# Two clearings moved to another place in GpSimd's list, in a kernel of six attentions and two feed-forwards on eight cores

## The chip, the cores and the metric

One Trainium2 chip; the program runs on 8 of its cores. Each core has its own 2 of the 16 batches and all of the weights; the cores exchange nothing. The metric is the device time in microseconds of the slowest core.

## What is computed

The input `x` is 16 batches of 128 tokens by 256 features, with a context `ctx` of the same shape. Four layers follow one another: a cross attention with RMS norms ahead of it and behind it, a cross attention with a layer norm behind it, a block of two attentions with 8-bit rounding and a gated feed-forward, and a block of a cross attention, a masked self attention and a feed-forward. Each attention has 16 heads of 16 features. What matters here is the beginning:

```python
def rmsnorm(x, g):
    return x * jax.lax.rsqrt(jnp.mean(x * x, axis=-1, keepdims=True) + EPS) * g
q_norm = rmsnorm(query, g_q)
c_norm = rmsnorm(context, g_c)
Q, K, V = q_norm @ Wq, c_norm @ Wk, c_norm @ Wv      # then split into 16 heads
attn = softmax(Q K^T * scale + mask)
out = rmsnorm(query + (attn @ V) @ Wo, g_out)
```

The third and fourth attention (indices 2 and 3) round their probabilities and values to whole numbers; only these use the wide value buffers that the change is about.

## The kernel before

Each core works on two batches, called 0 and 1, as two chains of stages that are interleaved by hand. The string `SCHEDULE` (L200 to L260) holds one order of all stages: `0power_ctx` is the stage `power_ctx` of batch 0. `make_order` (L263) turns it into `ORDER`, and each engine's block walks through `ORDER` and issues the stages that it has a step for. So one string sets the order of the instructions on every engine; engines meet only through semaphores, and each engine works through its own list in order. A stage that only one engine knows can be moved in the string without moving anything on the others.

The stages in question, by engine:

- **GpSimd** (L1195 to L1252). `power_ctx` and `power_x` (L1199) raise `var_eps` to the power -1/2 and give `rstd`; the first one waits for VectorE's constants too (`buffers_set`, L1202). `clear` (L1246) sets `v_wide[b]`, 128 partitions by 4608 bf16, to zero, one instruction for each batch, with no wait. `v_split` (L1208 to L1221) splits the float values of a batch into three bf16 parts: cast, subtraction, cast, subtraction (L1215, L1217, L1219, L1221). Its list begins: clear of batch 1, power_ctx 0, clear 0, power_x 0, power_ctx 1, power_x 1, v_split 0, v_split 1.
- **VectorE** (L875 to L1192). Statistics of the context and of x (L939 to L957; `var_eps` of an RMS norm is L954); `ctx_norm` (L963), which multiplies the context by `rstd` and so waits for the first power; `k_keep` (L980) and `v_keep` (L1004), which copy the keys and values out of PSUM; `max` (L1040) and `clamp` (L1051), the maxima of the scores; `late_consts` (L902 to L916), small constants among which `q_bias` (L905), `mask_weight` (L908), `d_inv` (L909), and as the last `d_score` (L916), which signals `late_consts_ready`; `mask_keep` (L1181); `norm` (L1010), the normalisation of x, `z`, which waits for the power of x. Behind `clamp` of the last heads of batch 0 its list is: late_consts, both k_keep of batch 1, mask_keep, norm of batch 1, dve_take of batch 1 (L1025), the four evacuations of batch 0 (L1083).
- **TensorE** (L563 to L778). `ctx_turn` (L570), `norm_turn` (L577), the turns of the context and of the normed context; two products that only keep the engine busy (`rest`, L756); `k` and `q` (L584), `v` (L608); `turn` (L622), the turn of `z`; mask and scores (L647, L667); `flip` (L682), the turn of probabilities; `mask_turn` (L752), which waits for `late_consts_ready`; `values` (L699). From the first probabilities on its list is: flip0 of batch 0, mask_turn, flip1, one busy product, flip2, turn of batch 1, flip3, both q of batch 1, values of batch 0.
- **ScalarE** copies turned tiles out of PSUM with gains (L785, L791, L809) and takes the exponentials (L836), each group of four heads behind its clamp.
- **SyncE** (L532 to L560) issues all transfers in a fixed list: context of batch 0, identity, feature constants, the first key and value weights (L538, `first_loaded`, for which `k` waits), context of batch 1, and so on.

The only reader of `wide_cleared` is VectorE's `v_keep` of the first quantised attention (L989), whose first write into `v_wide` comes at 78.4 us:

```python
def keep_values(t, c, b):
    a = PASSES[t]
    if a.quantised:
        n = QUANTISED.index(a.index)
        dve.wait_ge(v_rounded[b], n + 1)
        if n == 0:
            dve.wait_ge(wide_cleared[b], 1)
```

Of the kernel before, what the change touches and what calls it, by code (L numbers as in the profile page):

```python
# [197 lines left out]


SCHEDULE = """  # L200
1clear 0restof0 0restof0 0ctx_turn 0stats_ctx 0aggr_ctx 0square_ctx 0ctx_keep 0eps_ctx 0power_ctx 0clear 0ctx_norm
0norm_keep 0norm_turn 0restof0 1restof0 0k 1stats_ctx 1aggr_ctx 0stats_x 1ctx_turn 0k_keep0 1square_ctx 0aggr_x
0square_x 0v 1eps_ctx 0eps_x 1stats_x 0power_x 1power_ctx 0norm 0turn 1aggr_x 1square_x 1ctx_norm 0dve_take 0act_take
1norm_turn 0k_keep1 0q0 0v_keep 0consts 0q1 0q_keep0 0mask0 0q_keep1 0mask1 1ctx_keep 0mask2 1norm_keep 0mask3 0score0
0score1 0max0 1k 1eps_x 0clamp0 1power_x 0max1 1v 0v_split 0max2 0max3 0exp0 0clamp1 1v_keep 0clamp2 0clamp3
0late_consts 0exp1 0flip0 1v_split 0exp2 1k_keep0 1mask_turn 0flip1 1k_keep1 1mask_keep 0exp3 1norm 0churn2of0 0flip2
1dve_take 1turn 0first0 0flip3 1act_take 0evac0 0first1 1q0 0first2 1q1 0evac1 1q_keep0 0values0 0first3 0evac2
0values1 1q_keep1 1mask0 0evac3 1mask1 0values2 0denom0 0gather0 0values3 1mask2 0denom1 1mask3 0gather1 1score0
# [1085 lines left out]
```

## Time and profile before

| what | value |
|---|---|
| device time, median of 3 runs | 216.64 us (216.57 to 217.0) |
| device time of the profiled execution | 216.46 us |
| span of its slowest core, from first to last instruction | 214.7 us |
| spans of cores 0 to 7 | 214.7, 207.9, 213.8, 214.2, 212.6, 208.4, 212.6, 214.1 us |
| busy on core 0: TensorE, VectorE, ScalarE, GpSimd | 175.5, 152.3, 110.6, 60.4 us |
| chain that ended last, by engine | TensorE 57%, VectorE 24%, ScalarE 7%, GpSimd 5%, issue 5% |

How to read it: the chain that ended last is followed back from the last instruction, at each step to what released it. The timelines name an instruction's start, its duration, engine, line and tiles, and in square brackets the idle time ahead of it and what ended it; "x2" merges neighbours of one kind. PE is TensorE, DVE is VectorE, ACT is ScalarE, POOL is GpSimd. A duration counts from the issue, so an instruction that is held shows a long one. Two neighbours on one engine can overlap by some tenths of a microsecond in the records. "Time to landing" of a transfer counts from its issue.

### The profile page before, as it was taken

How to read it: one execution, taken by the hardware profiler on the slowest of the kernel's cores; microseconds unless marked ns; L12 is line 12 of the kernel's file. 1: busy time of each engine (PE TensorE's matmuls, PEld its weight loads, DVE VectorE, ACT ScalarE, POOL GpSimd, SP SyncE). 2: the span in 40 equal slices, each digit the busy share in tenths (PEclk: the TensorE clock that was granted, in tenths of full speed). 3: DMA queues.
4: the chain of work that ended last, by engine and by line, in shares of the span. 5: the costliest groups of instructions: out<-in, count | busy, mean ns of one | idle time of the engine just before them, and what ended most of it. 6: DMA issues, size and time to landing. Idle time of an engine off the chain costs nothing.

```text
span 214.7 us, 3690 instructions; the slowest of 8 cores (207.9 to 214.7 us)
## 1 busy us (share of the span) xinstructions
PE 175.5 (82%) x1320; PEld 140.4 (65%) x1320; DVE 152.3 (71%) x426; ACT 110.6 (52%) x374; POOL 60.4 (28%) x80
## 2 busy tenths in 40 slices
PE   3289398899999968476597679999998898778985
PEld 0166286667899647255385479889886666558884
DVE  3845959998735486889979864773789868996310
ACT  3104645836620137985493379005966826983540
POOL 8712600103001132528036055032134202701210
PEclk9999769999855596969858879999999999999999
DMA  4999999995000000000000000000000000000000
GB/s 102 247 243 266 342 328 264 353 277 193 3 0 0 0 2 0 3 0 2 0 5 0 0 2 3 0 0 3 0 0 5 0 0 3 2 0 3 0 24 24
DMA packets 5810, 14.47 MB, mean 67 GB/s; under 512 B 1056, under 2 KB 4128, under 8 KB 4768
## 3 DMA queue, kind: packets, MB, share of 16 engines
q1 hardware_dynamic: 5792, 14.24, 22.6%
q8 instruction: 10, 0.16, 0.3%
q14 instruction: 8, 0.07, 0.1%
HBM read 13.98 MB, written 0.26 MB: 66 GB/s over the span
## 4 chain that ended last, share of the span: by engine, by line
PE 57%; DVE 24%; ACT 7%; POOL 5%; issue 5%; DVEq 0%; POOLq 0%
PE ps L731 10%; PE ps L584 8%; PE ps L746 6%; PE ps L718 6%; PE ps L682 5%; DVE neg_max_raw L1040 5%; PE ps L702 5%; PE ps L667 5%; ACT prob L836 4%; POOL v_wide L1246 3%; PE ps L647 3%; DVE z L1012 2%; DVE probT L1071 2%; PE ps L694 2%; DVE probT L1083 2%
## 5 line engine op out<-in xcount | busy, mean ns | idle before, releaser
L1199 POOL TENSOR_TENSOR rstd<-var_eps,power 128x1 f32<-128x1 f32 x20 | 11.8, 590 | 104.4 <-DVE var_eps L957 71.6
L836 ACT ACTIVATE prob<-ps,neg_max 128x128 f32<-128x128 f32 x128 | 35.0, 401 | 7.8 <-DVE neg_max L1051 7.5
L833 ACT ACTIVATE prob<-ps,neg_max,d_score 128x128 f32<-128x128 f32 x64 | 28.3, 468 | 7.7 <-DVE neg_max L1049 7.7
L1040 DVE TENSOR_REDUCE neg_max_raw<-ps 128x4 f32<-128x512 f32 x40 | 26.5, 684 | 4.7 <-PE ps L667 4.7
L731 PE MATMUL ps<-hT,w 128*128 128x128 f32 x192 | 24.9, 289 | 1.5 <-DVE hT L1023 0.8
L731 PEld LDWEIGHTS ps<-hT,w 128*128 128x128 f32 x192 | 23.8, 203 | 2.5 <-issue 2.3
L1235 POOL TENSOR_TENSOR prob<-prob,prob_scale 128x512 f32<-128x512 f32 x16 | 17.5, 1096 | 23.3 <-DVE prob_scale L1064 23.3
L682 PE MATMUL ps<-ident,prob 128*128 128x128 f32 x128 | 21.8, 308 | 1.7 <-ACT prob L836 1.7
L584 PE MATMUL ps<-hT,weights 128*128 128x128 f32 x128 | 20.2, 310 | 3.1 <-ACT hT L809 1.6
L584 PEld LDWEIGHTS ps<-hT,weights 128*128 128x128 f32 x128 | 18.4, 220 | 5.1 <-issue 4.8
L809 ACT ACTIVATE hT<-ps,fvec 128x128 f32<-128x128 f32 x14 | 6.4, 460 | 29.7 <-PE ps L622 29.7
L682 PEld LDWEIGHTS ps<-ident,prob 128*128 128x128 f32 x128 | 16.5, 158 | 5.9 <-ACT prob L836 5.2
L718 PE MATMUL ps<-weights,attT 128*128 128x256 f32 x48 | 15.9, 462 | 2.3 <-ACT attT L849 1.5
L1083 DVE SCALAR_TENSOR_TENSOR probT<-ps,probT 128x512 f16<-128x512 f32 x24 | 15.6, 683 | 0.4 <-ACT probT L843 0.4
L849 ACT ACTIVATE attT<-ps 128x256 f32<-128x256 f32 x8 | 3.1, 384 | 24.2 <-PE ps L709 24.1
L746 PE MATMUL ps<-w,prob 128*128 128x256 f32 x64 | 14.7, 380 | 0.0
L843 ACT ACTIVATE probT<-ps 128x512 f16<-128x512 f32 x24 | 13.8, 650 | 1.7 <-PE ps L682 1.7
L1141 DVE TENSOR_TENSOR x<-ps,x 128x256 f32<-128x256 f32 x12 | 5.1, 423 | 13.1 <-PE ps L718 13.1
L833 ACT ACTIVATION_READ_ACCUMULATOR prob<-ps,neg_max,d_score 128x1 f32 x64 | 13.7, 214 | 0.0
L756 PE MATMUL ps<-stirred 128*128 128x512 bf16 x23 | 10.1, 498 | 3.8 <-DVE stirred L878 1.5
L718 PEld LDWEIGHTS ps<-weights,attT 128*128 128x128 f32 x48 | 9.7, 225 | 5.3 <-ACT attT L849 2.1
L746 PEld LDWEIGHTS ps<-w,prob 128*128 128x128 f32 x64 | 11.8, 190 | 1.6 <-ACT prob L864 0.2
(119 smaller groups left out, 335.3 us busy)
## 6 DMA issues: line engine op xcount, KB each, us to landing
weights<-in_attention_weights SPq DMA_DIRECT2D x5, 1024.0 KB, 17.4
w<-in_L_xattn_ff_w SPq DMA_DIRECT2D x1, 2048.0 KB, 25.9
w<-in_L_xattn_w SPq DMA_DIRECT2D x2, 1024.0 KB, 18.5
rvec<-in_row_constants SPq DMA_DIRECT2D x1, 1664.0 KB, 11.6
w<-in_L_xattn_ff_w SPq DMA_DIRECT2D x1, 1024.0 KB, 28.9
weights<-in_attention_weights SPq DMA_DIRECT2D x1, 512.0 KB, 5.6
weights<-in_attention_weights SPq DMA_DIRECT2D x2, 256.0 KB, 6.1
prob<-in_ctx SPq DMA_DIRECT2D x2, 128.0 KB, 3.8
```

The lines of the kernel that those rows point to most:

```text
L584: last = pe.matmul(dst(mt), weights[:, a.index, which, kt, mt * P:(mt + 1) * P], src[:, kt, :], start=(kt == 0), stop=(kt == KT - 1))
L682: last = pe.transpose(dst[:, j, :], src[:, c * CH + j, :], one[:, :])
L718: last = pe.matmul(y_out(b), attT[b][:, kt, :], weights[:, a.index, 3, kt, :], start=(kt == 0), stop=(kt == KT - 1))
L731: last = pe.matmul(dst[:, j * S:(j + 1) * S], w1[f.index][:, kt, c0:c0 + P], hT[b][:, kt, :], start=(kt == 0), stop=(kt == KT - 1))
L746: last = pe.matmul(down_out(f, b), hidden[b][:, m, :], w2[f.index][:, m, :], start=(m == 0), stop=(m == MT - 1))
L833: last = act.activation(prob[b][:, h, :], src, ACT.Exp, bias=bias, scale=d_score[:, i:i + 1], accum_out=sums[b][:, h:h + 1])
L836: last = act.activation(prob[b][:, h, :], src, ACT.Exp, bias=bias)
L843: act.activation(probT_parts[b][:, 0, heads_slice(c), :], heads_of(chunk_bank(b, c)), ACT.Identity, scale=PROB_SCALE).then_inc(probT_first ...
L1040: dve.tensor_reduce(dst[b][:, hs], heads_of(chunk_bank(b, c)), AX_X, ALU.max, negate=True).then_inc(done[b], 1)
L1083: dve.scalar_tensor_tensor(out=probT_parts[b][:, 1, hs, :], in0=heads_of(chunk_bank(b, c)), scalar=PROB_SCALE, in1=probT_parts[b][:, 0, hs ...
L1199: pool.tensor_tensor(rstd[b][:, :], var_eps[b][:, :], power[:, :], ALU.pow).then_inc(rstd_done[b], 1)
L1235: pool.tensor_tensor(prob[b][:, hs, :], prob[b][:, hs, :], prob_scale[b][:, hs].unsqueeze(2).broadcast_to([P, CH, S]), ALU.mult).then_inc( ...
```

## The change

The two stages `1clear` and `0clear` leave their places at the head of `SCHEDULE`. `1clear` comes to stand behind `1power_x`, and `0clear` behind `0clamp3`. Since only GpSimd has a step for `clear`, the lists of the other engines stay as they are. GpSimd's list now begins: power_ctx 0, power_x 0, power_ctx 1, power_x 1, clear 1, v_split 0, clear 0, v_split 1. No instruction is added or removed. The lines of the string are wrapped anew; the stages that move are these:

```diff
 SCHEDULE = """
-1clear 0restof0 0restof0 0ctx_turn 0stats_ctx 0aggr_ctx 0square_ctx 0ctx_keep 0eps_ctx 0power_ctx 0clear 0ctx_norm
...
-0score1 0max0 1k 1eps_x 0clamp0 1power_x 0max1 1v 0v_split 0max2 0max3 0exp0 0clamp1 1v_keep 0clamp2 0clamp3
+0restof0 0restof0 0ctx_turn 0stats_ctx 0aggr_ctx 0square_ctx 0ctx_keep 0eps_ctx 0power_ctx 0ctx_norm 0norm_keep
...
+0max0 1k 1eps_x 0clamp0 1power_x 1clear 0max1 1v 0v_split 0max2 0max3 0exp0 0clamp1 1v_keep 0clamp2 0clamp3 0clear
 0late_consts 0exp1 0flip0 1v_split 0exp2 1k_keep0 1mask_turn 0flip1 1k_keep1 1mask_keep 0exp3 1norm 0churn2of0 0flip2
```

## Rows read from the trace of the kernel before

**Rows 1.** The view of all cores: span from first to last instruction, mean granted TensorE clock.

```profile
core 0: 214.7 us, clock 0.897
...
core 5: 208.4 us, clock 0.943
...
core 7: 214.1 us, clock 0.896
```

**Rows 2.** The chain that ended last, core 0: start us, us, what.

```profile
5.28 3.89 POOL v_wide L1246
```

**Rows 3.** The timeline of GpSimd, core 0: start us, us, engine, line, operation, out<-in.

```profile
0.74 3.94 POOL L1246 MEMSET v_wide<- 128x4608 bf16 x1 [0.29 <-POOLq L1270]
4.72 0.56 POOL L1199 TENSOR_TENSOR rstd<-var_eps,power 128x1 f32<-128x1 f32 x1
5.23 3.94 POOL L1246 MEMSET v_wide<- 128x4608 bf16 x1
...
20.21 0.55 POOL L1199 TENSOR_TENSOR rstd<-var_eps,power 128x1 f32<-128x1 f32 x1 [4.95 <-DVE var_eps L954]
20.71 0.41 POOL L1215 CAST v_space<-v_raw 128x256 bf16<-128x256 f32 x1
21.20 0.67 POOL L1217 TENSOR_TENSOR v_rest<-v_raw,v_space 128x256 f32<-128x256 f32 x1
...
22.42 0.67 POOL L1221 TENSOR_TENSOR v_space<-v_rest,v_space 128x256 bf16<-128x256 f32 x1
23.03 0.42 POOL L1215 CAST v_space<-v_raw 128x256 bf16<-128x256 f32 x1
```

**Rows 4.** The timeline of VectorE, core 0, first 10 us.

```profile
3.51 0.22 DVE L948 SCALAR_TENSOR_TENSOR mean_square<-moments 128x1 f32<-128x1 f32 x1
3.76 0.15 DVE L954 TENSOR_SCALAR var_eps<-mean_square 128x1 f32<-128x1 f32 x1
5.31 4.00 DVE L963 TENSOR_SCALAR prob<-prob,rstd 128x256 f32<-128x256 f32 x1 [1.40 <-POOL rstd L1199]
```

**Rows 5.** The timeline of TensorE, core 0.

```profile
9.37 0.69 PE L577 MATMUL ps<-ident,prob 128*128 128x128 f32 x2 [5.57 <-DVE prob L963]
...
10.86 2.05 PE L584 MATMUL ps<-normed_ctxT,weights 128*128 128x128 f32 x8
...
16.18 1.13 PE L584 MATMUL ps<-hT,weights 128*128 128x128 f32 x8
...
25.59 0.48 PE L752 MATMUL ps<-ident,mask_weight 128*128 128x128 f32 x1 [3.43 <-DVE d_score L916]
...
27.99 0.64 PE L622 MATMUL ps<-ident,z 128*128 128x128 f32 x2
```

**Rows 6.** The first transfer of weights on core 0: its issue, and time to landing.

```profile
L538 SPq DMA_DIRECT2D weights<-in_attention_weights x1: 432/432/432, 2.1 to 2.1; - x1
...
DMA to landing us min/median/max: 5.6/5.6/5.6
```

**Rows 7.** The same transfer on core 7: time to landing.

```profile
DMA to landing us min/median/max: 7.6/7.6/7.6
```

**Rows 8.** The timeline of VectorE, core 0, from 21 to 27 us.

```profile
21.98 0.39 DVE L1051 TENSOR_SCALAR neg_max<-neg_max_raw 128x4 f32<-128x4 f32 x1
...
22.60 0.58 DVE L1051 TENSOR_SCALAR neg_max<-neg_max_raw 128x4 f32<-128x4 f32 x2
23.10 0.40 DVE L905 TENSOR_SCALAR q_bias<-fvec 128x64 f32<-128x64 f32 x1
...
23.68 0.69 DVE L908 CAST mask_weight<-weight_mask 128x128 f32<-128x128 int32 x1
...
25.00 0.53 DVE L916 TENSOR_SCALAR d_score<-d_qk 128x2 f32<-128x2 f32 x1
...
26.31 0.34 DVE L1010 TENSOR_SCALAR z<-x,rstd 128x256 f32<-128x256 f32 x1
```

**Rows 9.** The timeline of TensorE, core 7.

```profile
28.11 0.63 PE L622 MATMUL ps<-ident,z 128*128 128x128 f32 x2
```

More of the change, by code:

```diff
@@ L200 @@
 SCHEDULE = """
-1clear 0restof0 0restof0 0ctx_turn 0stats_ctx 0aggr_ctx 0square_ctx 0ctx_keep 0eps_ctx 0power_ctx 0clear 0ctx_norm
-0norm_keep 0norm_turn 0restof0 1restof0 0k 1stats_ctx 1aggr_ctx 0stats_x 1ctx_turn 0k_keep0 1square_ctx 0aggr_x
-0square_x 0v 1eps_ctx 0eps_x 1stats_x 0power_x 1power_ctx 0norm 0turn 1aggr_x 1square_x 1ctx_norm 0dve_take 0act_take
-1norm_turn 0k_keep1 0q0 0v_keep 0consts 0q1 0q_keep0 0mask0 0q_keep1 0mask1 1ctx_keep 0mask2 1norm_keep 0mask3 0score0
-0score1 0max0 1k 1eps_x 0clamp0 1power_x 0max1 1v 0v_split 0max2 0max3 0exp0 0clamp1 1v_keep 0clamp2 0clamp3
+0restof0 0restof0 0ctx_turn 0stats_ctx 0aggr_ctx 0square_ctx 0ctx_keep 0eps_ctx 0power_ctx 0ctx_norm 0norm_keep
+0norm_turn 0restof0 1restof0 0k 1stats_ctx 1aggr_ctx 0stats_x 1ctx_turn 0k_keep0 1square_ctx 0aggr_x 0square_x 0v
+1eps_ctx 0eps_x 1stats_x 0power_x 1power_ctx 0norm 0turn 1aggr_x 1square_x 1ctx_norm 0dve_take 0act_take 1norm_turn
+0k_keep1 0q0 0v_keep 0consts 0q1 0q_keep0 0mask0 0q_keep1 0mask1 1ctx_keep 0mask2 1norm_keep 0mask3 0score0 0score1
+0max0 1k 1eps_x 0clamp0 1power_x 1clear 0max1 1v 0v_split 0max2 0max3 0exp0 0clamp1 1v_keep 0clamp2 0clamp3 0clear
 0late_consts 0exp1 0flip0 1v_split 0exp2 1k_keep0 1mask_turn 0flip1 1k_keep1 1mask_keep 0exp3 1norm 0churn2of0 0flip2
```

## The prediction

> **What bounds the kernel now.** I read the view of all cores first. The slowest core has a span of 214.7 us, and five more lie within 2.1 us of it; only cores 1 and 5 end near 208 us, and there the granted clock is 0.943 and not 0.897 [rows 1]. The profiled execution took 216.46 us, so 1.76 us lie outside the span; the sum is made against it. It stands 0.18 us under the median of 216.64 us. About 0.2% (0.43 us) is what a measurement of this kernel can tell from no change; I use that once, for the chances.
>
> Then the chain that ended last: it begins with GpSimd's clearings of `v_wide` [rows 2]. GpSimd's timeline says why. Its list starts with a clearing of 3.94 us, then comes the first power, then the second clearing [rows 3]. VectorE had `var_eps` of the first context at 3.91 us [rows 4], but the power starts at 4.72, behind the clearing. Then the normalisation of L963 is issued at 5.31 and takes 4.00 us. The same shape (128x256 float, SBUF to SBUF, a tensor and a per-partition scalar) takes 0.34 us at L1010 with GpSimd idle [rows 8]. It ends at 9.31 us, 0.14 us behind the clearing that began at 5.23 [rows 3, 4]. So a running clearing holds such an instruction until it is over. TensorE turns the result at 9.37 and forms the first keys at 10.86 [rows 5].
>
> Who is held? The `mean_square` of one element and two SBUF inputs ran 0.22 us inside the first clearing, and so did `var_eps`, 0.15 us [rows 4]. Around 22 us GpSimd splits values, and there the small instructions of VectorE show the hold as well: a clamp of 128x4 takes 0.39 us and two more 0.58, `q_bias` 0.40, the cast of `mask_weight` 0.69 and `d_score` of 128x2 0.53 us [rows 8]. Each ends within 0.1 us of the end of the GpSimd instruction beside it; two clamps end at 23.18, behind the split's last subtraction at 23.09 [rows 3, 8]. An instruction that reads PSUM is not held. The Trainium skill (GPSIMD Engine Reference, Key points) says that GpSimd shares SBUF interfaces with VectorE and contends with instructions in a two-port mode or with two SBUF inputs. The trace agrees on the first kind; the 0.22 us of `mean_square` speaks against the second kind where GpSimd only writes. By the rule alone the move does not remove a hold but takes it to whatever such instructions run beside the clearings next, which is what the sum below prices from rows.
>
> **The front, a gain.** With the clearings gone from the head, the first power runs from about 4.0 to 4.56 us, L963 from 4.6 to 4.95, and TensorE turns it at 5.0 in place of 9.37, a gain of 4.4 us there. ScalarE copies it out, and the keys could start at about 6.6. They need the first weights, whose transfer is issued at 2.1 and lands 5.6 us later on core 0, at 7.7 [rows 6], and 7.6 us later on core 7, at 9.7 [rows 7]. So the keys move from 10.86 to 7.8 on core 0 and to 9.8 on core 7: a gain of 3.05 us and of 1.06 us; the row of the keys reads the same on both cores, 10.86 [rows 5]. No queue of transfers is moved; SyncE issues the same list, and before this change a late landing was hidden and now it is not. VectorE's chain behind the keys, through to `z`, the scores and the last early power, keeps its spacing. One unknown: the first eight products took 2.05 us and eight later ones 1.13 [rows 5], so early work may run at the slow pace. Bounds are 0 and about 1.2 us (one such group, plus some turns); I take 0, as core 7 moves by only one microsecond.
>
> **The new holds, a loss.** Below I keep the clock of before, as if the front had gained nothing, and subtract the gain last. GpSimd's list becomes power, power, power, power, clearing of batch 1, split of batch 0, clearing of batch 0, split of batch 1.
>
> First clearing: it starts where the split starts now, behind the last early power of 20.21, at 20.71, and ends at 24.65 [rows 3]. The maxima read PSUM and go on, but the clamp issued at 21.98 [rows 8] waits until 24.68 in place of 22.37, 2.3 us. ScalarE's exponentials of heads 4 to 15 stand behind it, and VectorE's late constants too.
>
> The split then runs from 24.69 and takes 2.38 us (20.71 to 23.09 now [rows 3]), so it ends at 27.07, and the second clearing runs from 27.01 to 30.95. VectorE goes through clamps, `q_bias`, `mask_weight` and `d_score` with the split beside it, as it does now with both splits. Its first cast runs from 24.69 to 25.10, the subtraction starts 0.49 us behind the cast's start, at 25.18 [rows 3]. The two clamps take the end of the cast, as they now take that of a subtraction, and `q_bias` is issued 0.01 us behind that end (now 23.10 against 23.09), at 25.11, just ahead of the subtraction, so it should slip in. Then `mask_weight` is held to the subtraction's end at 25.85 and ends at 25.94; `d_score`, issued 0.63 us behind that (24.37 to 25.00 now), waits from 26.57 for the split's last subtraction and ends at 27.10, as it now does at 25.53 [rows 8]. In the trace an instruction of VectorE that waits at the end of a GpSimd one goes first (the two clamps at 23.09 against the cast recorded at 23.03 [rows 3, 8]), so it beats the clearing. TensorE's turn of the mask, which stands behind `d_score` at 25.59 [rows 5], comes at 27.15.
>
> Then the second hold. `z` of batch 1 (L1010) is issued 0.78 us behind the end of `d_score`: 26.31 now, 27.88 then [rows 8], 0.9 us into the second clearing. It has exactly the shape of L963, so it ends 0.14 us behind the clearing, at 31.09. TensorE turns it at 31.15 in place of 27.99 [rows 5]: 3.16 us later. TensorE's list is in order, so the flips, queries and values of both batches stand behind that turn. Its flips ahead of it are done by 27.15 + 2.40 = 29.55 even at today's pace, so they cover nothing and cost nothing.
>
> Net at that turn: 3.16 - 3.05 = +0.1 us on core 0, 3.16 - 1.06 = +2.1 us on core 7, where the turn is at 28.11 now [rows 9]. From there on the order is the same and the engines are dense, so the shift stays. Split values are wanted only for the first PV products after that turn, and the cleared buffers only by the quantised layers, long behind; both late ends cost nothing.
>
> **Sum.** Core 0: 214.7 + 0.1 = 214.8. Core 7: 214.1 + 2.1 = 216.2. The slowest core sets the time: 216.2 + 1.76 = 218.0 us. Bounds: if the weights land early on all the slow cores, 214.8 + 1.76 = 216.6; if the slowest core itself lands like core 7, 214.7 + 2.1 + 1.76 = 218.6, and with half of the slow-pace cost 219.2.
>
> **Rivals.** (a) *The constant misses its gap.* If `q_bias` loses to the subtraction, or the clearing wins over the waiting `d_score`, then `d_score` ends at 30.98, 5.45 us later than now, the mask's turn follows, and so does all of TensorE: 5.45 - 1.06 = +4.4 us on core 7, 218.5 + 1.76 = 220.3 us. For it: margins of 0.1 us. Against it: the order seen at 23.09. (b) *The clock pays it back, faster.* Cores 1 and 5 run the same list 6 us faster at a higher granted clock [rows 1]. If the moved idle time of TensorE gives every slow core that clock, core 5's 208.4 us plus a net of at most 2.3 gives 210.7 + 1.76 = 212.5 us. It decides at the point where all six slower cores leave the long slow stretch; one that stays keeps the time. Six of eight hold one now, which speaks against. (c) *The holds don't bite in the new place,* since VectorE's instructions get in between. Then only the gain is left: 214.1 - 1.06 + 1.76 = 214.8 us. Against it: L963, the same shape, held to the end of a clearing on a 5.31 us issue. (d) *The change does not do what it says,* the keys staying at 10.86: that would take weights that land only then, and they land at 7.7 and 9.7; that gain and hold cancel is the low end of the main case.
>
> **Numbers.** Main case 0.64 (0.54 slower, 0.10 within 0.2%), (a) 0.18, (b) 0.08, (c) 0.08, and 0.02 for a small other gain or none, half each. Faster 0.17, same 0.11, slower 0.72. The predicted time is 218.0 us. The main case alone gives 216.6 to 219.2; with (a) up to 0.6 more than 220.3 for its own slow pace, and (c) at the low end, the range is 214.8 to 220.9 us. It leaves out (b) and a few in a hundred above.
>
> **What would show it.** Right: the first power near 4.0 us, L963 of 0.35 us, keys within 0.2 us of the landing of the weights, a clamp of 2.7 to 3 us beside the first clearing, `z` of batch 1 of 3 us or more ending 0.14 us behind the second, and its turn later than now by 0 to 2.2 us. `d_score` tells (a): 0.5 us, or near 4. Wrong: `z` of 0.34 us with a clearing beside it, keys far from the landing, or equal turns with spans that differ by the granted clock.

## The result, and the profile of the changed kernel

The changed kernel takes 220.55 us (median of 4 runs, 220.13 to 233.0) and the kernel before 216.6 us: a ratio of 1.0164, with a 95% interval of 1.0131 to 1.0197. It is slower, by some 3.6 us by the ratio. The prediction was 218.0 us with a range of 214.8 to 220.9. In some executions, the one of 233.0 us among them, the cores of a die ran longer at a lower granted clock; the ratios leave such executions out. The direction, the front gain at the keys and the lengths of the two holds came as forecast, but the size is 2.5 times the 1.4 us forecast. Most of what is missing arises behind the turn of `z`, where the prediction let the shift stay as it was. The time lies in the stated range only because rival (a) had widened it: the main case ended at 219.2 us, and (a) did not happen.

The profiled execution took 220.13 us, with a span of 218.3 us on core 4, the slowest. The view of all cores, two of its lines:

```profile
core 3: 209.5 us, clock 0.935
core 4: 218.3 us, clock 0.883
```

The rows below are of core 4. In the kernel before, that core ended at 212.6 us and started the stages below at the same times as core 0 up to the turn of `z`, within 0.02 us. GpSimd's timeline:

```profile
4.00 0.56 POOL L1199 TENSOR_TENSOR rstd<-var_eps,power 128x1 f32<-128x1 f32 x1 [3.55 <-DVE var_eps L954]
...
19.56 3.94 POOL L1246 MEMSET v_wide<- 128x4608 bf16 x1
23.44 0.46 POOL L1215 CAST v_space<-v_raw 128x256 bf16<-128x256 f32 x1
23.98 0.67 POOL L1217 TENSOR_TENSOR v_rest<-v_raw,v_space 128x256 f32<-128x256 f32 x1
...
25.84 3.94 POOL L1246 MEMSET v_wide<- 128x4608 bf16 x1
```

The first power runs at 4.00 and not behind a clearing at 4.72 [rows 3]. The first clearing now stands at 19.56 and the second at 25.84, with the split of batch 0 between them. VectorE's timeline:

```profile
4.59 0.35 DVE L963 TENSOR_SCALAR prob<-prob,rstd 128x256 f32<-128x256 f32 x1 [0.74 <-POOL rstd L1199]
...
20.83 2.69 DVE L1051 TENSOR_SCALAR neg_max<-neg_max_raw 128x4 f32<-128x4 f32 x1
20.90 2.62 DVE L1004 COPY v_raw<-ps 128x256 f32<-128x256 f32 x1
21.23 2.31 DVE L1051 TENSOR_SCALAR neg_max<-neg_max_raw 128x4 f32<-128x4 f32 x2
21.37 2.20 DVE L905 TENSOR_SCALAR q_bias<-fvec 128x64 f32<-128x64 f32 x1
...
23.89 0.21 DVE L908 CAST mask_weight<-weight_mask 128x128 f32<-128x128 int32 x1
...
24.25 0.42 DVE L913 TENSOR_TENSOR d_qk<-delta 128x1 f32<-128x1 f32 x1
...
24.91 0.27 DVE L916 TENSOR_SCALAR d_score<-d_qk 128x2 f32<-128x2 f32 x1
...
25.95 3.97 DVE L1010 TENSOR_SCALAR z<-x,rstd 128x256 f32<-128x256 f32 x1
```

L963 takes 0.35 us in place of 4.00 [rows 4]. The clamp beside the first clearing takes 2.69 us in place of 0.39, and `z` of batch 1, beside the second, 3.97 us in place of 0.34 [rows 8]. It ends at 29.92, which is 0.14 us behind the clearing (25.84 + 3.94 = 29.78), the same 0.14 as L963 had before. The instructions issued behind the clamp at 20.90, 21.23 and 21.37 also show long durations; all of these end at about 23.5, so they had been issued and stood in line. TensorE's timeline:

```profile
5.00 0.69 PE L577 MATMUL ps<-ident,prob 128*128 128x128 f32 x2 [1.13 <-DVE prob L963]
...
7.75 2.07 PE L584 MATMUL ps<-normed_ctxT,weights 128*128 128x128 f32 x8 [1.21 <-DMA weights<-in_attention_weights]
...
10.04 1.91 PE L608 MATMUL ps<-weights,normed_ctxT 128*128 128x256 f32 x4
...
13.34 2.05 PE L584 MATMUL ps<-hT,weights 128*128 128x128 f32 x8
15.18 1.91 PE L647 MATMUL ps<-batch_bias,ident_b 128*128 128x512 bf16 x4
17.02 1.19 PE L667 MATMUL ps<-k_heads,qT 32*128 32x256 f32 x16
...
25.23 0.48 PE L752 MATMUL ps<-ident,mask_weight 128*128 128x128 f32 x1 [4.21 <-DVE d_score L916]
...
29.98 0.69 PE L622 MATMUL ps<-ident,z 128*128 128x128 f32 x2 [2.14 <-DVE z L1010]
...
31.32 1.95 PE L584 MATMUL ps<-hT,weights 128*128 128x128 f32 x8
```

The turn of the normed context is at 5.00 in place of 9.37 and the keys at 7.75, 0.05 us behind the landing of the weights, in place of 10.86 [rows 5]. But the scores start at 17.02, while 18.21 was their place before on this core. The turn of `z` comes at 29.98, where core 4 had it at 27.98.

To see where the time goes I read five points off TensorE's timeline on each core and took the mean of the eight cores of one execution:

| kernel | keys (L584) | scores (L667) | mask turn (L752) | turn of `z` (L622) | first turn of attention (L709) | span |
|---|---|---|---|---|---|---|
| before | 10.86 | 18.28 | 25.65 | 27.79 | 33.37 | 212.29 |
| changed | 8.31 | 16.32 | 24.49 | 29.23 | 35.71 | 216.09 |

The change is 2.55 us ahead at the keys, 1.96 at the scores, 1.16 at the mask's turn, 1.44 behind at the turn of `z`, 2.34 behind at the first turn of attention and 3.80 behind at the end. The keys start with a landing that falls anywhere from 6.9 to 9.2 us over the cores and executions without the hold of L963, so stretches between two points are compared more safely than the points themselves.

### The profile page after: what moved, and what is told of

It is laid out like the page before. It is cut to its first block, busy times and chain, and to the rows that moved or that the text cites. A ratio compares the mean times of both kernels' runs of the same rounds, so it can differ in the third digit from the quotient of the medians.

```text
span 218.3 us, 3690 instructions; the slowest of 8 cores (209.5 to 218.3 us)
## 1 busy us (share of the span) xinstructions
PE 180.3 (83%) x1320; PEld 143.3 (66%) x1320; DVE 153.5 (70%) x426; ACT 110.8 (51%) x374; POOL 60.3 (28%) x80
## 4 chain that ended last, share of the span: by engine, by line
PE 55%; DVE 29%; ACT 6%; issue 6%; POOL 2%; DMA 1%; DVEq 0%; POOLq 0%
PE ps L731 10%; PE ps L584 8%; PE ps L746 6%; PE ps L718 6%; DVE neg_max_raw L1040 5%; PE ps L667 4%; ACT prob L836 4%; PE ps L682 4%; PE ps L702 3%; PE ps L647 3%; POOL rstd L1199 2%; DVE z L1012 2%; DVE probT L1071 2%; PE ps L699 2%; PE ps L694 2%
## 5 line engine op out<-in xcount | busy, mean ns | idle before, releaser
L584 PE MATMUL ps<-hT,weights 128*128 128x128 f32 x128 | 21.8, 327 | 3.1 <-ACT hT L809 1.6
L584 PEld LDWEIGHTS ps<-hT,weights 128*128 128x128 f32 x128 | 19.6, 233 | 5.1 <-issue 4.7
L756 PE MATMUL ps<-stirred 128*128 128x512 bf16 x23 | 9.6, 476 | 3.8 <-DVE stirred L878 1.5
```

The costliest lines, as they stand in the source:

```text
L584: last = pe.matmul(dst(mt), weights[:, a.index, which, kt, mt * P:(mt + 1) * P], src[:, kt, :], start=(kt == 0), stop=(kt == KT - 1))
```

## The experiments

All runs below were timed in five rounds against the kernel before, with the ratio and its 95% interval; e8 has two undisturbed executions only, and no ratio. The times of one kernel vary by more than 1% on these chips, with the granted clock, so differences under 1% between two experiments are read from the traces and not from the times. The means of eight cores, as above, and the ratios:

| kernel | keys | scores | mask turn | turn of `z` | first att. turn | span | ratio to before |
|---|---|---|---|---|---|---|---|
| changed, again | 7.89 | 15.36 | 23.52 | 28.27 | 34.57 | 214.25 | 1.0178 (1.0103 to 1.0253) |
| e1, one clearing early | 8.05 | 15.50 | 25.98 | 28.38 | 34.02 | 210.92 | 0.9964 (0.9914 to 1.0013) |
| e2, both in a quiet gap | 7.99 | 15.99 | 23.38 | 25.62 | 31.15 | 208.01 | 0.9921 (0.9880 to 0.9963) |
| e3, two-input `z`, late clearings | 8.04 | 15.71 | 23.87 | 26.16 | 31.76 | 210.07 | 0.9959 (0.9912 to 1.0007) |
| e4, two-input L963, early clearings | 7.82 | 15.32 | 22.69 | 24.95 | 30.75 | 209.29 | 0.9883 (0.9820 to 0.9945) |
| e5, first late clearing alone | 7.96 | 15.69 | 23.90 | 26.30 | 32.03 | 209.90 | 0.9852 (0.9775 to 0.9929) |
| e6, clearing behind both splits | 7.93 | 15.92 | 27.18 | 29.57 | 35.37 | 214.96 | 0.9999 (0.9940 to 1.0058) |
| e7, e4 with busy products in front | 8.38 | 16.07 | 23.59 | 25.63 | 31.18 | 207.20 | 0.9841 (0.9771 to 0.9911) |
| e8, changed, busy products in the wait | 7.93 | 15.48 | 23.64 | 28.39 | 33.70 | 210.09 | none |
| e9, e4 with x of batch 1 ahead | 7.90 | 15.37 | 22.74 | 25.01 | 30.49 | 206.50 | 0.9834 (0.9785 to 0.9882) |

The theory at the start: the holds cost more than the front gives back. The rival: the granted clock alone makes the difference.

**The changed kernel again**, on another chip and beside e5 to e7, with no edit.

> The changed kernel itself, beside the kernel before on the chip of the next three. If its loss comes from the holds, the turn of z stands 14.3 us or more behind the first scores on every core again, and the time is 1.2 to 2% above the kernel before. If the loss was one of that chip's clock, the ratio is within 0.5% of 1.

Ratio 1.0178, against 1.0164 the first time. The turn of `z` is 12.9 us behind the scores on every core, not the 14.3 that I had written (a slip of mine: 29.98 - 17.02 = 12.96 in the first trace as well). The loss is the kernel's and not one chip's.

**e1, one clearing early.** The clearing of batch 1 goes back to the head; that of batch 0 stays late.

```diff
-0restof0 0restof0 0ctx_turn ... 0power_ctx 0ctx_norm
+1clear 0restof0 0restof0 0ctx_turn ... 0power_ctx 0ctx_norm
-0max0 1k 1eps_x 0clamp0 1power_x 1clear 0max1
+0max0 1k 1eps_x 0clamp0 1power_x 0max1
```

> Only the clearing of batch 1 is back at the head; that of batch 0 stays late. If the holds explain the loss: the first power starts at 4.7 us, the normed context is out by 5.7, the keys still start at the landing of the weights (7.7 to 9.7 us), no clamp is held for 2.7 us, and the late clearing stands 3.9 us earlier against z of batch 1, which is held until it ends but turned about 2.3 us after the place it would have without a hold or less. Relative to the changed kernel the turn of z comes 2 to 3.9 us earlier, and the time is 216 to 218.5 us. If the granted clock alone makes the difference between the two kernels: the turn of z moves, but the time stays near 220 us.

The keys keep the gain (8.05): one clearing ahead of the first power costs nothing, since the weights land later still. But `z` was not held, and the clamps were. VectorE on the slowest core:

```profile
19.57 0.39 DVE L1051 TENSOR_SCALAR neg_max<-neg_max_raw 128x4 f32<-128x4 f32 x1
...
20.20 4.40 DVE L1051 TENSOR_SCALAR neg_max<-neg_max_raw 128x4 f32<-128x4 f32 x2
20.70 3.93 DVE L905 TENSOR_SCALAR q_bias<-fvec 128x64 f32<-128x64 f32 x1
```

and GpSimd beside it:

```profile
20.02 0.67 POOL L1221 TENSOR_TENSOR v_space<-v_rest,v_space 128x256 bf16<-128x256 f32 x1
20.62 3.94 POOL L1246 MEMSET v_wide<- 128x4608 bf16 x1
```

The clamp issued at 20.20 waited for the split's last subtraction, which ends at 20.69, and then for the whole clearing, recorded at 20.62 and over at 24.56. In the kernel before a clamp in that same position, waiting at the end of a subtraction, went ahead of the next cast [rows 3, 8]. So it does not go ahead of a clearing. That is a rule of my prediction that fell. With the mask's turn 10.5 us behind the scores the turn of `z` is as late as in the changed kernel (12.88 us behind the scores against 12.92, at 28.38 against 28.27 in the repeat), so the stated 2 to 3.9 us did not come. The time, 216.73 us in the median and 215.8 by the ratio, is nevertheless well below the changed kernel's. Part of that lies in front of the first turn of attention (34.02 against 34.57 and 35.71), the greater part behind it. So a late `z` does not by itself make the changed kernel's loss. What differs here is the place of the wait: in e1 TensorE waits ahead of the mask's turn, and goes from there to the turn of `z` without one, in 2.40 us; in the changed kernel it waits 2.14 us directly ahead of the turn of `z`.

**e2, both clearings in a quiet gap.** They stand behind the power of the first post norm and behind the first bias of batch 1, where VectorE has hardly a one-tensor instruction from SBUF to SBUF.

```diff
-... 1power_x 1clear 0max1 ... 0clamp3 0clear
+... 1power_x 0max1 ... 0clamp3
-0v_keep 0power_post 1flip1
+0v_keep 0power_post 1clear 1flip1
-1dve_take 1bias 1k_keep0
+1dve_take 1bias 0clear 1k_keep0
```

> Both clearings stand behind the powers of the first post norms, where VectorE has hardly an instruction from SBUF to SBUF with one tensor. If the holds explain the loss: the front gain stays (keys at the landing of the weights), the clamp takes under 0.5 us, z of batch 1 takes 0.35 to 0.7 us, its turn comes 1 to 3 us earlier than in the kernel before, and the time is 213.5 to 216 us. If the loss is the slow pace of TensorE's early work (keys to scores 9.3 us where it was 7.4), the turn comes at the time of before minus 1 us at most and the time is 215.5 to 217. If the clock alone decides, the time may be anything from 212 to 220 with equal turns.

The clamp takes 0.39 us, `z` of batch 1 0.34, and the turn of `z` comes at 25.62: 2.2 us ahead of the kernel before and 3.6 ahead of the changed one. Its ratio of 0.9921 makes 214.9 us of 216.6. The front gain is real, then, and up to the turn of `z` the holds ate it.

**e3, a two-input `z` in the changed kernel.** The same values, as a product of two tensors.

```diff
-dve.tensor_scalar(z[b][:, :], x[b][:, :], rstd[b][:, 0:1], None, ALU.mult)
+dve.tensor_tensor(z[b][:, :], x[b][:, :], rstd[b][:, 0:1].broadcast_to([P, D]), ALU.mult)
```

> The changed kernel with z of the first layer as a product of two tensors in SBUF (the reciprocal root broadcast), so that it no longer is a tensor and a scalar. If only instructions of the one-tensor kind are held by a clearing: z of batch 1 takes 0.4 to 0.5 us beside the second clearing instead of 3.97, its turn comes 2 to 2.5 us earlier than in the changed kernel, and the time falls from 220.5 to 217.5 to 219. If instructions with two SBUF inputs are held as well: 3.9 us and 220.5 us as before.

VectorE and GpSimd on the slowest core:

```profile
25.15 0.41 DVE L1010 TENSOR_TENSOR z<-x,rstd 128x256 f32<-128x256 f32 x1
```

```profile
25.06 3.94 POOL L1246 MEMSET v_wide<- 128x4608 bf16 x1
```

The product runs in 0.41 us in the midst of the clearing that began 0.09 us earlier. The turn of `z` moves from 29.23 (or 28.27) to 26.16 and the ratio from 1.016 to 0.996, which makes 215.7 us and is less than the 217.5 to 219 expected. With one instruction changed, the loss is gone, and the time falls by more (4.4 us) than the turn of `z` moves. This is the strongest run against a clock that differs for reasons of its own.

**e4, a two-input L963 in the kernel before.** Both clearings stay at the head.

```diff
-dve.tensor_scalar(ctx_z[b], ctx_tok[b], rstd[b][:, 0:1], None, ALU.mult)
+dve.tensor_tensor(ctx_z[b], ctx_tok[b], rstd[b][:, 0:1].broadcast_to([P, D]), ALU.mult)
```

> The kernel before with the normalisation of the context as a product of two tensors in SBUF; both clearings at the head. If only the one-tensor kind is held: L963 takes 0.4 to 0.5 us at 5.3 us beside the second clearing instead of 4.00, the keys start at the landing of the weights instead of 10.86, nothing is held at 20 to 30 us that was not held before, and the time is 214 to 216 us, the same as with both clearings in a quiet gap within 0.7 us. If two-input instructions are held: 4 us, and 216.6 us.

```profile
5.31 0.42 DVE L963 TENSOR_TENSOR prob<-prob,rstd 128x256 f32<-128x256 f32 x1 [1.33 <-POOL rstd L1199]
```

It takes 0.42 us where L963 took 4.00 [rows 4], the keys start with the landing of the weights on seven cores and 0.40 us behind it on one, nothing is held later, and the ratio is 0.9883 (214.1 us, 0.8 below e2 where 0.7 at most was stated). Nothing had to be moved for the gain that the change was to bring.

**e5, the first late clearing alone**; the second is in the quiet gap.

```diff
-... 1v_keep 0clamp2 0clamp3 0clear
+... 1v_keep 0clamp2 0clamp3
-0v_keep 0power_post 1flip1
+0v_keep 0power_post 0clear 1flip1
```

> The changed kernel with the second clearing in the quiet gap, so that only the clamp is held. By the theory of the two holds: clamp 2.7 us, turn of the mask 8.1 us behind the first scores (7.4 with no hold), z of batch 1 of 0.35 us, its turn about 2.3 us behind that of the mask's end and so 2.1 to 2.4 us ahead of the changed kernel's; time as with the two-input z in the late place, 0.2 to 0.6% under the kernel before. If the first hold is the costly one: within 1 us of the changed kernel.

The clamp takes 2.69 us on every core, but the mask's turn is only 8.2 us behind the scores, against 7.4 without a hold. The turn of `z` is at 26.30, so the first hold costs 0.8 us and the second the rest. The ratio, 0.9852, is under the forecast band and rests on two undisturbed executions of twelve (211.86 and 214.85 us); e3 has the same hold and nearly the same five points and gives 0.9959, which shows how much the rest of the kernel scatters.

**e6, one clearing behind both splits**, the other in the quiet gap, meant to hold `z` alone.

```diff
-... 1power_x 1clear 0max1 ... 0clamp3 0clear
-0late_consts 0exp1 0flip0 1v_split 0exp2
+... 1power_x 0max1 ... 0clamp3
+0late_consts 0exp1 0flip0 1v_split 0clear 0exp2
-0v_keep 0power_post 1flip1
+0v_keep 0power_post 1clear 1flip1
```

> One clearing in the quiet gap, the other behind both splits, where only z of batch 1 is held. Clamp 0.4 us, turn of the mask 7.4 us behind the first scores, z of batch 1 of about 3.2 us, its turn 1.5 us behind where it is with no hold (4.0 us behind that of the mask instead of 2.4). The time is about 1.5 us above that with both clearings in the quiet gap, so 0 to 0.5% under the kernel before. If a hold of z is hidden: equal to the quiet gap, 0.8% under.

The label is wrong: it held `d_score` and not `z`. VectorE and GpSimd, slowest core:

```profile
24.48 4.40 DVE L916 TENSOR_SCALAR d_score<-d_qk 128x2 f32<-128x2 f32 x1
...
29.66 0.34 DVE L1010 TENSOR_SCALAR z<-x,rstd 128x256 f32<-128x256 f32 x1
```

```profile
24.32 0.67 POOL L1221 TENSOR_TENSOR v_space<-v_rest,v_space 128x256 bf16<-128x256 f32 x1
24.93 3.94 POOL L1246 MEMSET v_wide<- 128x4608 bf16 x1
```

`d_score`, issued at 24.48 beside a subtraction that ends at 24.99, is passed over by the clearing recorded at 24.93, and ends 4.40 us after its issue. The mask's turn stands 11.3 us behind the scores. This is rival (a) of the prediction, in another place, and it costs at the turn of `z` 29.57 - 25.62 = 3.95 us against e2. The whole front gain is spent: the turn of `z` is 1.8 us later than in the kernel before, and no earlier than in the changed kernel. Yet the ratio is 0.9999. As in e1, the wait lies ahead of the mask's turn and not directly ahead of that of `z`.

**e7, e4 with five more busy products**, three ahead of the turn of the normed context and two behind it.

```diff
-1clear 0restof0 0restof0 0ctx_turn 0stats_ctx ...
-0norm_keep 0norm_turn 0restof0 1restof0 0k ...
+1clear 0restof0 0restof0 0ctx_turn 0restof0 0restof0 0restof0 0stats_ctx ...
+0norm_keep 0norm_turn 0restof0 1restof0 0restof0 0restof0 0k ...
```

> The kernel before with the two-input normalisation and five more products of the kind that only keep TensorE busy, three ahead of the turn of the normed context and two behind it. If the early work runs slow because TensorE stood idle, the products of the first keys, values and queries take less on most cores (keys 1.1 to 1.6 us in place of 2.05), scores start 7 us or less behind the keys on every core (7.4 to 10.5 without), and the time is equal or up to 1 us less than with the two-input normalisation alone. If it is not the idle time: 2.05 us again, and the later start of the keys on cores whose weights land early costs 0.3 us.

The eight key products take 1.05 to 2.03 us over the eight cores, with 2.07 in the changed kernel; under 1.6 on three cores only. The scores start 6.4 to 8.0 us behind the keys on seven cores and 11.5 on core 6, where VectorE waits 2.62 us for x of batch 1; 7 us or less, as expected of every core, came on two. So idle time has a part in the early slow pace, but filling it is no clear gain: the keys start 0.6 us behind the landing of the weights in the mean, against 0.1 in e4, and the ratio (0.9841) is not told from e4's.

**e8, busy products in the wait of the changed kernel.**

```diff
-1dve_take 1turn 0first0
+1dve_take 0churn3of0 0churn3of0 0churn3of0 0churn3of0 1turn 0first0
```

> The changed kernel with four products that only keep TensorE busy, put where it waits 2.1 us for the held z of batch 1. If the slow pace behind that wait is due to the wait: the eight query products behind the turn take 1.1 to 1.5 us in place of 1.95, the stretch from the turn of z to the first turn of attention 5.5 to 5.9 us in place of 6.3 to 6.5, and the time is 0.5 to 1.5 us under the changed kernel's 220.6 (ratio to the kernel before 1.010 to 1.014 in place of 1.016 to 1.018). If not: 1.95 and 6.4 us again.

TensorE on core 0:

```profile
25.45 1.91 PE L756 MATMUL ps<-stirred 128*128 128x512 bf16 x4
27.80 0.69 PE L622 MATMUL ps<-ident,z 128*128 128x128 f32 x2 [0.43 <-DVE z L1010]
28.27 0.69 PE L682 MATMUL ps<-ident,prob 128*128 128x128 f32 x4
29.03 1.13 PE L584 MATMUL ps<-hT,weights 128*128 128x128 f32 x8
```

The eight query products take 1.13 us on seven cores and 1.07 on one, where the changed kernel has 1.94 or 1.95 on all. From the turn of `z` to the first turn of attention it is 5.31 us in place of 6.47 and 6.30. So the slow pace there went with the wait. The turn of `z` itself stands 12.91 us behind the scores, as in the changed kernel. The median of all seven executions is 220.48 us; the two undisturbed ones took 217.99 and 218.02 us, beside 216.67 to 217.25 us for the kernel before on the same chip and 219.46 to 222.69 us for the changed kernel in its two runs. That is some 1 us above the kernel before in place of 3.6, so it gives back 2.6 us where 0.5 to 1.5 were expected; with two executions the size stays open.

**e9, e4 with x of batch 1 loaded ahead of the first query weights.**

```diff
-sp.dma_start(weights[:, 0, 0, :, :], ...).then_inc(weights_loaded[0], 16)
 sp.dma_start(x[1][:, :], dram["x"][1]).then_inc(x_loaded[1], 16)
+sp.dma_start(weights[:, 0, 0, :, :], ...).then_inc(weights_loaded[0], 16)
```

> The kernel before with the two-input normalisation, and x of batch 1 loaded ahead of the first query weights. If the landing of x of batch 1 is the second bound of the front: no core shows a wait of VectorE for x longer than 0.5 us, scores start 7.0 to 7.5 us behind the keys on every core, and the time is equal to that of the two-input normalisation alone or up to 0.7 us lower (ratio 0.982 to 0.990). If the query weights then land too late: a wait of TensorE at the first queries and no gain.

No core waits for x longer than 0.41 us, the scores stand 7.47 us behind the keys in the mean (7.42 to 7.62 over the cores), and the ratio of 0.9834 is the best of all. It is 1.66% under the kernel before (213.0 us of 216.6), though its interval overlaps with those of e4, e5 and e7.

## Why the prediction was right on direction and short on size

The sum took the time of core 7, with a front gain of 1.06 us. In the changed kernel's trace the weights landed there at 8.83 us and not 9.7, so the gain was 1.98 us; with it the sum's own terms give 3.16 - 1.98 = +1.2 us at the turn of `z`, and the turn moved from 28.11 to 29.16. Its span grew from 214.1 to 217.9 us. So on the core that the forecast was made for, the front and the holds are right within 0.2 us, and 2.7 us were added behind the turn of `z`.

- *The front gain*: right at the keys. They start within 0.1 us of the landing of the weights on every core (7.75 against 7.7 on core 4). The turn of the context is 4.4 us earlier, and the landing leaves 3.1 of that to the keys on core 4, as forecast for one that lands early.
- *"VectorE's chain behind the keys keeps its spacing", and the slow pace taken as 0 with a bound of 1.2 us*: this failed on two cores. From keys to scores it was 7.35 us on core 4 before and 9.27 now, 1.9 us more. The eight query products take 2.05 us there in place of 1.13 [rows 5], the masks 1.91 in place of 1.05 at the same stage. I had bounded one group; on cores 4 and 6 it was all groups up to 17 us. On the other six the query products take 1.13 us and keys to scores 7.38 to 7.85 us, and in the repeat, which loses as much, 1.13 and 7.37 to 7.87 on all eight. Why two cores ran slowly here and none there stays open, and the loss does not need it. I also reasoned that the slowest core would be one whose weights land late and which starts little earlier. Core 4 is one whose weights land early: it gained 3.1 us at the keys and had only 1.2 of it left at the scores. Cores 2, 5 and 7, with landings at 8.6 to 9.1 us, end within 0.5 us of it, so the landing did not decide. On the mean of the cores the loss is 0.6 us (8.01 against 7.42), nearly all from cores 4 and 6.
- *A second landing.* x of batch 1 is waited for on some cores, 1.01 us on core 6:

```profile
12.09 0.43 DVE L939 BATCH_NORM_STATS2 stats<-x 128x6 f32<-128x256 f32 x1 [1.01 <-DMA x<-in_x]
```

VectorE's statistics of it stand ahead of `z` of batch 0, whose turn is 5.02 us behind the keys there and 4.35 on core 4. I had named only the weights.

- *The first hold*: its length is right, 2.69 us for a forecast of 24.68 - 21.98 = 2.7. Its effect on `d_score` was forecast wrongly. I let VectorE walk through `q_bias`, `mask_weight` and `d_score` with the split beside it. But `q_bias` had been issued during the hold and ran in a burst behind it, by 23.57, and `mask_weight` ran in 0.21 us at 23.89 without being held, so that the mask's turn came 8.2 us behind the scores and not 27.15 - 18.21 = 8.9.
- *The gap at the second clearing*: the outcome (no hold of `d_score`, 0.27 us) was as forecast, for another reason. `d_score` was issued 0.93 us ahead of the clearing. The rule that I used, that a waiting VectorE instruction goes first, is refuted by e1 and e6, which held a clamp and `d_score` for 4.40 us.
- *The second hold*: `z` ends 0.14 us behind the clearing, as forecast, and the turn of `z` stands 12.96 us behind the scores (29.98 - 17.02), where the working gave 31.15 - 18.21 = 12.94. The holds alone make 12.9 - 9.5 = 3.4 us between these two points (9.5 before, from the means).
- *"From there on the shift stays"*: failed. The sum saw that TensorE would stand idle ahead of the turn and gave that no price beyond its length. TensorE waits 2.1 us there and stays for longer at the lower of its two clocks, 1.2 GHz in place of 2.4. In the windows view the slowest core of the changed kernel has

```profile
20.00:35.00 15.00, 8.45 (x64) 6.79 (x64) 13.36 (x27) 6.38 (x21) 11.71 (x10) 0.66 0.95 313
```

the slowest core of the kernel before

```profile
20.00:35.00 15.00, 10.82 (x91) 8.53 (x91) 12.31 (x38) 7.51 (x24) 4.85 (x9) 0.77 0.97 320
```

and the slowest core of e8

```profile
20.00:35.00 15.00, 9.57 (x83) 6.26 (x82) 14.14 (x33) 6.11 (x20) 10.87 (x10) 0.77 0.98 330
```

where the first number behind the busy times of the engines, 0.66 or 0.77, is the granted clock. It is 0.66 on all eight cores in both traces of the changed kernel, 0.77 to 1.00 with a mean of 0.86 in the kernel before, and 0.77 on all eight in e8. The lower clock is there ahead of the wait (0.50 from 25 to 28 us on both slowest cores), and the wait prolongs it: from 30 to 32 us it is 0.50 in the changed kernel and 0.85 before. From the turn of `z` to the first turn of attention it takes 6.47 us in place of 5.58: 0.9 us lost, which e8 gives back.

- *The rest*: between the first turn of attention and the end the means differ by 1.5 us (180.38 against 178.91), with a granted clock of 0.883 on core 4 for 0.895 there before. Only core 3 had 0.935, and it ended at 209.5 us. All other cores were slower than the slowest core of before, so rival (b) went the other way. The repeat (179.68, ratio 1.0178) says that this part belongs to the change. Over the eight undisturbed executions of the changed kernel the spans of all cores have a mean of 215.7 us and the granted clock one of 0.889; the kernel before has 211.2 us and 0.913 beside the repeat, so the loss in the mean of the cores, 4.5 us, is larger than in the one pair of traces above. Three runs point at the wait directly ahead of the turn of `z`. e1 and e6 turn `z` as late behind the scores or later (12.9 and 13.7 us), with the wait in another place, and have 210.3 us at 0.914 and 211.5 us at 0.912. e8 has the changed kernel's holds with that wait filled: 211.4 us at 0.914 in its two undisturbed executions, with 211.4 us at 0.915 for the kernel before beside it. That the wait lowers the clock in the later part too is thus likely; how it does, and how much is due to it, no run shows.

In all, on the mean of the cores of the two traces: front gain -2.55 us, slow pace and landing of x +0.59, first hold +0.80, second hold +2.60, slow pace behind it +0.90, rest +1.46; the sum is +3.80, the difference of the spans. The front and the holds make +1.44 of it, and what follows the turn of `z` +2.36.

The Trainium skill (GPSIMD Engine Reference, Key points) says that GpSimd contends with VectorE instructions that have two SBUF inputs. That has a boundary here. A product of two SBUF tensors ran in 0.41 and 0.42 us inside a clearing (e3, e4). Beside GpSimd's subtraction, which also reads, `d_qk` took 0.42 us and ended at 24.67 with it (24.65) in the changed kernel. The rule agrees with the trace in this one place where GpSimd reads, and not where it only writes.

## What to carry to other kernels

Before a GpSimd instruction of several microseconds is moved off a stall, list the VectorE instructions with one tensor from SBUF to SBUF that will run beside it in the new place: even a clamp, of 0.17 us when nothing runs beside it, waited for the end of a clearing. Changing the form of the held instruction, here to a product of two SBUF tensors, removed the hold without moving anything. And a gain at the front counts only down to the next landing. In this kernel a wait of TensorE in the midst of work at the lower clock cost its length and then a longer stretch at that clock; waits of the same cause in another place (e1, e6) did not cost the kernel its 1.6%. So a shift that is worked out at one point is not yet the shift at the end.

## What the runs showed of the hardware that I had not expected

- A VectorE instruction that waits for GpSimd's subtraction is passed over by a clearing behind it (4.40 us for a clamp in e1 and for `d_score` in e6), while one that waits ahead of a cast goes first [rows 3, 8].
- Five VectorE instructions are issued behind a held one and then run in a burst. The copy out of PSUM at 20.90 shows 2.62 us only because it stands in line; the same copy took 0.41 us at 13.43.
- The eight query products at 31 us take 1.94 or 1.95 us on every core behind a TensorE wait of 2.1 us, 1.07 to 1.13 when four empty products fill that wait, and anything from 1.07 to 1.95 in the kernel before, which has no wait there.
